# Expert results added straight into the output by indirect transfers, and six residual rows in the aggregation

### Which function is being tuned?

```python
xn = layernorm(x)                                  # x is 1250 x 1024
x = x + gcn(xn, edges) + linear_attention(xn)      # 20,000 edges, 16 heads
s = layernorm(x)
logits = s @ gate_w.T + gate_b                     # 8 experts, the best two are kept
gate = softmax(where(among_best_two, logits, -inf))
y = einsum('bsd,edo->bseo', s, expert_w) + expert_b
out = x + einsum('bseo,bse->bso', y, gate)
```

### What was edited?

- Aggregation: `xrow` has six places in place of four. Loads are still issued four tiles ahead, so the load for tile u + 4 waits for the store of tile u - 2 and no longer for that of tile u.
- Experts: `slot_y`, the transfers that fill it, the gathers out of it and the final multiply-and-add are gone. `sp` stores `x2` to `out` ahead of the expert tiles. The list of slots now also carries the token's row and its gate value (two columns to a slot where one was). After `dve` has put a tile with its bias into `ybuf`, `act` multiplies it in place with the gate values, and `pool` adds it to the rows of `out` with one indirect transfer that accumulates in DRAM. `ybuf` remains one tile: `dve` may write the next once the addition has landed, which `pool` awaits between the two half gathers two rounds on. Empty slots aim at a row outside `out` and are dropped.
- The gate values are computed before the counts of the routing are taken, not after the list of slots. On ScalarE and VectorE the scaling and the copying out of an expert's last tile stand ahead of the splitting of the next expert's weight slabs 4 to 7; the work for a tile after the last one is gone on both.

The diff, without the declarations (`RING = 6`, `FAR = 4096`; `y_free` starts at `START`) and repeated `% 4` to `% RING`:

```diff
@@ -172,7 +171,7 @@
         keep("hw_first", [P, 2, 2, KT, P], F32, pb)
-        xrow = keep("xrow", [P, 4, QW], F32, pb)
+        xrow = keep("xrow", [P, RING, QW], F32, pb)
         resty = keep("resty", [P, QW], F32, pb)
...
@@ -481,14 +476,14 @@
                 q, t = u // TT, u % TT
-                if u >= 4:
-                    sp.wait_ge(g_out[u % 4], stored(u % 4, u))
-                sp.dma_start(xrow[:, u % 4, :], x[t * P:(t + 1) * P, q * QW:(q + 1) * QW]).then_inc(g_x[u % 4], 16)
+                if u >= RING:
+                    sp.wait_ge(g_out[u % RING], stored(u % RING, u))
+                sp.dma_start(xrow[:, u % RING, :], x[t * P:(t + 1) * P, q * QW:(q + 1) * QW]).then_inc(g_x[u % RING], 16)
...
                 sp.wait_ge(g_free, u + 1)
-                sp.dma_start(y1[q // 2, t, :, (q % 2) * QW:(q % 2 + 1) * QW], xrow[:, u % 4, :]).then_inc(g_out[u % 4], 16)
+                sp.dma_start(y1[q // 2, t, :, (q % 2) * QW:(q % 2 + 1) * QW], xrow[:, u % RING, :]).then_inc(g_out[u % RING], 16)
...
@@ -583,36 +577,28 @@
-            def store_tile(T, e, last):
-                for c in range(NC):
-                    sp.wait_ge(y_copied[c], T + 3)
-                    sp.dma_start(slot_y[ds(T * P, P), c * CW:(c + 1) * CW],
-                                 ybuf[:, c, :]).then_inc((z_stored if last else y_stored)[c], 16)
+            for t in range(TT):
+                n = LAST if t == TT - 1 else P
+                sp.dma_start(out[t * P:t * P + n, :], x2[0:n, t, :]).then_inc(s_out, 16)
...
                 more, begin = tiles(sp, e)
-                with sp.Fori(0, more) as i:
-                    store_tile(tile_of(begin + i), e, last)
                 T = tile_of(begin + more)
...
                     load_expert(e + 2, par)
-                store_tile(T, e, last)
                 if not last:
+                    for c in range(NC):
+                        sp.wait_ge(y_copied[c], T + 3)
                     load_bias(e + 1)
-            sp.wait_ge(slots_filled, 16 * (KT - 1))
             sp.wait_ge(s_cnti, 1)
...
-            for t in range(TT):
-                n = LAST if t == TT - 1 else P
-                sp.wait_ge(comb_b, t + 1)
-                sp.dma_start(out[t * P:t * P + n, :], x2[0:n, t, :]).then_inc(s_out, 16)
+            more, begin = tiles(sp, E - 1)
+            sp.wait_ge(y_added, 16 * (begin + more + 1))
+            apart(sp)
             sp.wait_ge(s_out, 16 * TT)
...
@@ -779,7 +765,7 @@
                    allow_small_or_imprecise_dtypes=True).then_inc(s_route_const, 1)
-            g.iota(token[:, :], [[P, TT]], base=0, channel_multiplier=1,
+            g.iota(token[:, :], [[0, 2], [P, TT]], base=-FAR, channel_multiplier=1,
                    allow_small_or_imprecise_dtypes=True).then_inc(s_route_const, 1)
...
@@ -806,16 +792,15 @@
-            def gather_tile(T):
-                for c in range(NC):
-                    pool.wait_ge(mt_trans, START + 2 * T - 1 + c if c else START + 2 * T - 1)
-                    apart(pool)
-                    g.tensor_copy(here[:, c:c + 1], slots[:, ds(T, 1)]).then_inc(here_ready, 1)
-                    pool.wait_ge(here_ready, 2 * T + c + 1)
-                    apart(pool)
-                    g.indirect_dma_start(xg[:, c, :], None, x2n_half[c][:, :],
-                                         bass.IndirectOffsetOnAxis(ap=here[:, c:c + 1], axis=0)).then_inc(xg_ready[c], 16)
+            def gather_half(T, c):
+                pool.wait_ge(mt_trans, START + 2 * T - 1 + c if c else START + 2 * T - 1)
+                apart(pool)
+                g.tensor_copy(here[:, c:c + 1], slots[:, ds(T, 1)]).then_inc(here_ready, 1)
+                pool.wait_ge(here_ready, 2 * T + c + 1)
+                apart(pool)
+                g.indirect_dma_start(xg[:, c, :], None, x2n_half[c][:, :],
+                                     bass.IndirectOffsetOnAxis(ap=here[:, c:c + 1], axis=0)).then_inc(xg_ready[c], 16)
...
@@ -827,31 +812,41 @@
                                      bass.IndirectOffsetOnAxis(ap=here[:, c:c + 1], axis=0)).then_inc(xg_ready[c], 16)
+            def aim(T):
+                apart(pool)
+                g.tensor_copy(there[:, :], target[:, ds(T, 1)]).then_inc(there_ready, 1)
+            def add_tile(T):
+                pool.wait_ge(y_scaled, NC * (T + 1))
+                pool.wait_ge(there_ready, T + 1)
+                apart(pool)
+                g.indirect_dma_start(out[:, :], bass.IndirectOffsetOnAxis(ap=there[:, 0:1], axis=0),
+                                     ybuf[:, :, :].rearrange("p c n -> p (c n)"), None, bounds_check=N - 1,
+                                     oob_is_err=False, compute_op=ALU.add).then_inc(y_added, 16)
+            def tile_added(T):
+                pool.wait_ge(y_added, 16 * (T + 1))
+                pool.sem_inc(y_free, 1)
+                aim(tile_of(T + 1))
             more, begin = tiles(pool, E - 1)
-            with pool.Fori(0, begin + more + 1) as T:
-                gather_tile(tile_of(T + 1))
-            for c in range(NC):
-                pool.wait_ge(y_stored[c], START + 16 * begin)
-                apart(pool)
-            def gather_results(t, i, at, done):
-                n = LAST if t == TT - 1 else P
-                g.indirect_dma_start(gathered[0:n, at, :], None, slot_y[:, :],
-                                     bass.IndirectOffsetOnAxis(ap=pos[0:n, i, t:t + 1], axis=0)).then_inc(done, 16)
-            for t in range(TT):
-                gather_results(t, 0, t, a_gathered)
-            pool.wait_ge(s_pos, 1)
-            for c in range(NC):
-                pool.wait_ge(z_stored[c], START + 16 + 16 * more)
-                apart(pool)
-            for t in range(TT):
-                if t >= 6:
-                    pool.wait_ge(comb_b, t - 5)
-                gather_results(t, 1, TT + t % 6, b_gathered[t // 2])
+            gather_half(1, 0)
+            gather_half(1, 1)
+            pool.wait_ge(targets_ready, 1)
+            aim(0)
+            gather_half(2, 0)
+            gather_half(2, 1)
+            pool.wait_ge(s_out, 16 * TT)
+            add_tile(0)
+            with pool.Fori(2, begin + more + 1) as T:
+                gather_half(tile_of(T + 1), 0)
+                tile_added(tile_of(T - 2))
+                gather_half(tile_of(T + 1), 1)
+                add_tile(tile_of(T - 1))
+            tile_added(tile_of(begin + more - 1))
+            add_tile(tile_of(begin + more))
...
@@ -1054,16 +1049,27 @@
+            def scale(T):
+                for c in range(NC):
+                    act.wait_ge(y_copied[c], T + 3)
+                    apart(act)
+                    a.mul(ybuf[:, c, :], ybuf[:, c, :], gate[:, ds(T, 1)]).then_inc(y_scaled, 1)
...
                         prepare(begin + i + 1, h)
-                for h in range(2):
-                    prepare(begin + more + 1, h)
-                    if not last:
+                    scale(tile_of(begin + i))
+                if not last:
+                    for h in range(2):
+                        prepare(begin + more + 1, h)
+                        if h == 1:
+                            scale(tile_of(begin + more))
                         for k in range(4 * h, 4 * h + 4):
                             high(e + 1, k, 1 - par)
+                else:
+                    scale(tile_of(begin + more))
...
@@ -1175,8 +1181,8 @@
                 dve.wait_ge(xb_ready, u + 1)
-                v.scalar_tensor_tensor(out=xrow[:, u % 4, :], in0=bank(4 + u % 4, QW), scalar=dis[:, t:t + 1],
-                                       in1=xrow[:, u % 4, :], op0=ALU.mult, op1=ALU.add).then_inc(g_free, 1)
+                v.scalar_tensor_tensor(out=xrow[:, u % RING, :], in0=bank(4 + u % 4, QW), scalar=dis[:, t:t + 1],
+                                       in1=xrow[:, u % RING, :], op0=ALU.mult, op1=ALU.add).then_inc(g_free, 1)
                 for b in range(TT):
...
@@ -1345,6 +1351,16 @@
             v.tensor_tensor(both[:, :, :], oneh[:, 0], oneh[:, 1], ALU.add).then_inc(s_both, 1)
+            dve.wait_ge(s_ge, 1)
+            link(v.tensor_scalar(gd[:, 3, :], gd[:, 1, :], 1.0, None, ALU.add))
+            link(v.reciprocal(gd[:, 2, :], gd[:, 3, :]))
+            link(v.tensor_tensor(gd[:, 3, :], gd[:, 1, :], gd[:, 2, :], ALU.mult))
+            link(v.tensor_tensor(sel[:, 0, :], one, two, ALU.is_lt))
+            link(v.tensor_tensor(sel[:, 1, :], two, one, ALU.is_lt))
+            for i in range(2):
+                link(v.tensor_tensor(gab[:, 1, i, :], sel[:, i, :], gd[:, 2, :], ALU.mult))
+                link(v.tensor_tensor(gab[:, 2, i, :], sel[:, 1 - i, :], gd[:, 3, :], ALU.mult))
+                link(v.tensor_tensor(gab[:, 0, i, :], gab[:, 1, i, :], gab[:, 2, i, :], ALU.add))
             dve.wait_ge(route_done, 1)
...
@@ -1381,26 +1396,20 @@
             link(v.tensor_tensor(hota[:, :, :], across(nums[:, 0:MAXT], MAXT), along(posa[:, :], MAXT), ALU.is_equal))
-            for i in range(2):
```

(94 more changed lines are left out.)

### What does the profiler show before the change?

One profiled execution on the slowest core, in us unless ns is written; L12 is line 12 of the kernel. 1 busy time (PEld: TensorE's weight loads), 2 busy tenths in 40 slices (PEclk: granted clock), 3 DMA queues, 4 the chain that ended last, 5 costly groups with the idle time before them and its releaser, 6 DMA issues.

```text
span 1593.9 us, 26331 instructions
## 1 busy us (share of the span) xinstructions
PE 1408.8 (88%) x8396; PEld 1241.5 (78%) x8460; DVE 761.6 (48%) x1492; ACT 465.5 (29%) x777; POOL 385.9 (24%) x382
## 2 busy tenths in 40 slices
PE   5787778987889999999999999997999499999980
PEld 2465566887879999999999999996888388888860
DVE  7755443414354444444444444445454435444536
ACT  7412222401023232323333333332223023223310
POOL 7421443233230101010101010004034212122233
PEclk9999999998999999999999999998998599999995
DMA  4110111244321111111111101004234336665557
GB/s 152 52 36 17 60 46 71 73 134 127 96 87 73 39 67 37 69 40 66 40 66 43 63 33 59 1 1 140 77 128 145 126 96 239 237 237 201 215 205 280
DMA packets 64820, 158.19 MB, mean 99 GB/s; under 512 B 8010, under 2 KB 29210, under 8 KB 64320
## 3 DMA queue, kind: packets, MB, share of 16 engines
q1 hardware_dynamic: 55200, 127.20, 22.7%
q0 software_dynamic: 9568, 30.30, 6.1%
HBM read 120.05 MB, written 55.78 MB: 110 GB/s over the span
## 4 chain that ended last, share of the span: by engine, by line
PE 74%; DMA 8%; DVE 6%; issue 5%; POOL 2%; ACT 2%; DVEq 2%; SPq 1%; POOLq 0%; ACTq 0%
PE PB L1579 6%; PE PB L1581 6%; PE PB L1580 6%; DMA y_scratch<-xrow 5%; PE PB L1756 5%; PE PB L1757 5%; PE PB L1759 5%; PE PB L1615 5%; PE PB L1638 4%; PE PB L1481 4%; PE PB L1563 2%; PE PB L1565 2%; PE PB L1564 2%; PE PB L1522 2%; PE PB L1523 2%
## 5 line engine op out<-in xcount | busy, mean ns | idle before, releaser
L1579 PE MATMUL PB<-xh,hw 128*128 128x416 f32 (+1 forms) x576 | 205.0, 356 | 5.5 <-ACT qf L966 5.5
L1581 PE MATMUL PB<-xh,hw 128*128 128x416 f32 (+1 forms) x576 | 203.0, 352 | 0.0
L1580 PE MATMUL PB<-xl,hw 128*128 128x416 f32 (+1 forms) x576 | 202.8, 352 | 0.0
L1756 PE MATMUL PB<-mwh,mth 128*128 128x512 f32 x368 | 149.0, 405 | 1.3 <-issue 1.3
L1481 PE MATMUL PB<-ohs,ohd 128*128 x471 | 105.8, 346 | 48.8 <-DVE ohs L1127 32.6
L1757 PE MATMUL PB<-mwl,mth 128*128 128x512 f32 x368 | 144.5, 393 | 0.0
L705 POOL CAST hw<-hraw 128x1024 fp32r<-128x1024 f32 x24 | 24.9, 1037 | 455.5 <-PE PB L1581 450.7
L1481 PEld LDWEIGHTS PB<-ohs,ohd 128*128 x534 | 51.7, 97 | 101.5 <-issue 84.4
L1550 PE MATMUL PB<-hh,AT 128*128 128x256 f32 x400 | 103.7, 298 | 18.2 <-DVE hr L1141 9.2
L1579 PEld LDWEIGHTS PB<-xh,hw 128*128 128x128 f32 x576 | 108.6, 189 | 7.6 <-ACT qf L966 6.5
L1125 DVE TENSOR_SCALAR ohd<-iota,dc 128x128 f16 x178 | 60.0, 337 | 113.9 <-PE PB L1481 101.7
(11 more groups left out here) (261 smaller groups left out, 3147.7 us busy)
## 6 DMA issues: line engine op xcount, KB each, us to landing
mraw<-expert_w SPq DMA_DIRECT2D x64, 512.0 KB, 7.5
slot_y<-x SPq DMA_DIRECT2D x7, 2560.0 KB, 12.1
slot_y<-ybuf SPq DMA_DIRECT2D x46, 256.0 KB, 3.4
count_rests<-ATf POOLq DMA_DIRECT2D x9, 640.0 KB, 3.3
xrow<-x SPq DMA_DIRECT2D x40, 128.0 KB, 2.4
y_scratch<-xrow SPq DMA_DIRECT2D x40, 128.0 KB, 2.4
yrow<-y_scratch SPq DMA_DIRECT2D x20, 256.0 KB, 2.9
x2n_half<-xhat SPq DMA_DIRECT2D x20, 256.0 KB, 2.5
```

What stands on the lines that cost most here:

```text
L1579: mm(bank(i, n), hw[:, wi, 0, k, :], xh[:, k, c0:c0 + n], start=(k == 0), stop=False)
L1580: mm(bank(i, n), hw[:, wi, 0, k, :], xl[:, k, c0:c0 + n], start=False, stop=False)
L1581: ins = mm(bank(i, n), hw[:, wi, 1, k, :], xh[:, k, c0:c0 + n], start=False, stop=(k == KT - 1))
L1756: mm(y[c], mth[:, k, :], mwh[par][:, k, c * CW:(c + 1) * CW], start=(k == 0), stop=False)
```

### What were the times without the change?

| what | value |
|---|---|
| median of 3 runs | 1596.5 us (1591.99 to 1597.85) |
| time of the profiled execution | 1595.47 us |
| its span, first to last instruction | 1593.9 us |
| mean granted TensorE clock | 0.957 of full speed |
| busy: PE, DVE, ACT, POOL | 88%, 48%, 29%, 24% of the span |
| chain that ended last | PE 74%, DMA 8%, DVE 6%, issue 5%, POOL 2%, ACT 2% |
| aggregation of the graph layer | about 312 to 446 us |
| expert tiles | about 1270 to 1536 us |

### What was expected?

The prediction took two stretches to matter, the tail behind the last expert tile and the aggregation's store-to-store chain: 1596.5 - 46 - 12 + 4, about 1543 us, range 1528 to 1560.

### Did it help?

The changed kernel takes 1547.88 us (median of 4 runs, 1541.04 to 1551.84) against 1595.2 us before: ratio 0.97, 95% interval 0.9659 to 0.974, so 47 us less.

| stretch | before | after | difference |
|---|---|---|---|
| start to the first store of an aggregated row tile | 322.1 | 324.4 | +2.3 |
| first to last of these 40 stores | 121.0 | 92.9 | -28.1 |
| last store to the first expert matmul (L1756, after L1748) | 829.8 | 829.9 | +0.1 |
| first to last high-by-high expert matmul, 23 tiles | 273.3 | 283.1 | +9.8 |
| from there to the end | 47.7 | 14.6 | -33.1 |

The account below looks back on a forecast made before the run.

Parts of the forecast that it names:

- -46 for the tail: Behind the last expert tile: gathers, multiply-adds and output stores move under the tiles, tail about 12 us, minus 46.
- -12 for the aggregation: Aggregation: with an older store awaited, TensorE or VectorE sets the pace; 25 to 30 of 40 tiles gain, minus 12.
- +4 for routing and start: Wider routing operations and moved gate chain, about 2 us, and output stores competing with expert 1's weights, about 2: plus 4.
- 0 for the expert tiles: Expert tiles: the added copy, scaling and addition should be hidden, so the sum holds no term for them.
- after 1536 us 58 us follow with little matrix work: End of the kernel before: 58 us after 1536 us spent on gathers, 20 multiply-adds and the output stores.
- The new tail: Behind the last tile stay copy and scaling, about 3 us, and one accumulating transfer, with issue some 9: about 12 us.
- an assumed 2.2 for 25 to 30 tiles: Aggregation: a tile's 20 matmuls take about 2.2 us at full clock against 2.8; 25 to 30 tiles gain half a microsecond.
- the stops at the quarter boundaries stay and eat part of it: Aggregation: stops for the loads of h and the rest tiles stay and eat part of the gain, leaving minus 12.
- should be hidden: Under the expert tiles: the chain of about 13 us has a tile of roughly 12 us and PSUM's second half as slack.
- the slower case: Expert tiles: additions landing after over 16 us stretch each of 23 tiles by 3 us or more, about 1610 us; slower 0.04.
- At changes of expert the later weight splits may cost a little: Expert tiles, at changes of expert: later weight splits may cost a little; no size given.
- the output stores of 5 MB: Start of the experts: these stores compete with expert 1's weights while the first tile's rows are gathered, about 2 us.

### Why was the prediction right in its time, and where its terms were off?

The change takes the kernel from 1595.2 to 1547.88 us, and the forecast was 1543 with a range of 1528 to 1560. The time fits, but three of the four terms were mis-sized and their errors cancelled, which is luck. The terms were -46 for the tail, -12 for the aggregation, +4 for routing and start, 0 for the expert tiles; measured were -33, -28, +1.4 (from the last store of normalised rows to the list of slots) and +9.8, beside +2.3 us ahead of the first store of the aggregation, where nothing had been changed.

- *The main cause of the outcome.* Two gains of like size on paths that don't touch. In the aggregation, a load of residual rows no longer waits for the store just issued on the same queue, and that queue's waits for stores fell from 85.5 to 1.5 us (with six places for these rows and nothing else changed the kernel took 1568.66 us in place of 1595.34). And the combination of the experts' results has left the tail, which fell from 47.7 to 14.6 us (with the additions into the output alone 1574.63 us in place of 1596.18).
- *The tail, -46 forecast, -33 measured.* The step that failed is "after 1536 us 58 us follow with little matrix work". The last product began after 1536 us: the last high-by-high matmul starts at 1546.2 us, and the stretch from 1536 us to the end, from which I took the tail, held 11.7 us of TensorE's busy time. The tail was 47.7 us. The new tail was forecast as 12 us and is 14.6: last copy and scaling end at 1533.8, the issue of the addition starts at 1534.9, and the span ends 10 us later. That part held.
- *The aggregation, -12 forecast, -28 measured.* The mechanism was right: SyncE's waits for stores fell from 85.5 to 1.5 us, and TensorE sets the pace now. The size came from the steady tiles alone, 2.8 us falling to an assumed 2.2 for 25 to 30 tiles. The steady pace became 2.40 us, a smaller gain. The 2.2 was a misreading of the trace before: between 316 and 349 us it has 264 matmuls in 32.39 us of busy time, 2.45 us for the twenty of a tile. What failed is "the stops at the quarter boundaries stay and eat part of it": they shrank too, from 9.5, 9.5 and 5.6 us to 4.3, 4.8 and 2.4 us, 13 of the 28 us at three tiles. At the first two, the queue had stood behind stores, so that it asked late for the next quarter of h (the features that the aggregation multiplies): VectorE waited 12.5 us for the two loads of h before and 1.3 us after, 3.4 us with the six places alone and 12.8 us with the additions alone. The stores beside these loads took 6.5 and 6.7 us. After idle stretches TensorE also worked at a granted clock of 0.50, for 11.7 us before and 3.0 us after, by estimate 4 us of the gain. The third stop, behind an addition of remainders, shrank for a reason that stays open. That it was the wait and not the room is shown by a kernel with four rows loaded three tiles ahead: 1573.56 us, four fifths of the gain.
- *The expert tiles, no cost forecast, +9.8 us measured.* The step that failed is that the chain of copy, scaling and addition "should be hidden". It is, as long as nothing holds it: the additions land in 6.4 us at the median, 10.1 at most, under the 16 us at which I had let the slower case begin. But at a change of expert the bias is asked for behind 4 MB of weights and lands after 14.1 us; the copy waits for it, the addition for the copy, the next copy for the addition, and GpSimd issues the following gather only after it has awaited and issued additions. I had looked at the cost of the new links, not at what an old and free wait (29.0 us of VectorE's time before) would do once it was a part of the chain. With the bias asked for ahead of the weights, into a place of its own, and the weights a few microseconds later, the expert tiles took 275.2 us in place of 283.1 and the kernel 1538.5 us. "At changes of expert the later weight splits may cost a little" named the right place but not what costs there: with the splits put ahead of copy and scaling again, the kernel took 1549.31 us. TensorE's waits for splits fell from 3.5 to 1.2 us, those for gathered rows rose from 8.7 to 12.0 us. VectorE waited only 4.2 us for the bias in that kernel, so the splits ahead of the copy did there what the late bias does in the changed one.
- *Routing and start.* The list of slots came 1.4 us later; the output stores of 5 MB, priced at 2 us, did not delay the first tile measurably: from the list to the first product it is 8.2 us before and 8.5 us after.

The additions of successive tiles are awaited one by one. The Trainium skill, DMA: Bandwidth & Descriptors, section "Rules for kernel authors", says why that can't simply be dropped: an accumulating DMA reads its destination and writes it later, and another write of the same bytes in between is lost. No run here shows that.

### What carries over to other kernels?

When loads and stores share an issuing queue, look at the age of what the load waits for: here a place emptied by the transfer just issued made the queue wait out a whole transfer per tile, and every slow transfer became a stop, also for the unrelated loads behind it; one tile of age gave 21.8 us, two tiles of age with two more places 26.7 us. When work that stood at the end is moved under a loop, list the waits in that loop that cost nothing so far, and ask which of them the new work now hangs on. And end a tail at the last matmul's own time, not where a coarse window begins.

### What did the runs show of the hardware?

- An indirect transfer that adds up to 128 rows of 4 KB into DRAM (2500 rows in 23 transfers, the others dropped) landed in 6.4 us at the median (6.0 to 10.1), against 6.7 us for an indirect gather of 128 such rows in the kernel before; its issue on GpSimd took 1.62 us against 0.94 us for that gather, which has no check of bounds.
- TensorE, idle for 5.65 us up to 362.2 us at a stop of the aggregation in the kernel before, was granted 0.50 of full speed (1.2 GHz) from 359 to 365 us, and 1.00 from 368 to 371 us, busy all the while from 365 us on.
- The broadcast bias of 512 KB landed in 4.3 us asked for ahead of the weights, and in 14.1 us behind 4 MB of them on the same issuing engine. The Trainium skill, DMA: Bandwidth & Descriptors, section "Queues, rings and completion order", says that each DMA engine consumes the descriptors of a ring in order; the trace agrees, with 14.1 against 4.3 us, as far as landing times can show it.
